# Routing one-hots of a graph and mixture-of-experts kernel: all on VectorE, one tile per instruction, and the gather list signalled ahead of the rest

**Profiler page.** How to read it: one execution, slowest core, us unless ns; L and a number is a source line. 1 busy time by engine, 2 the same in 40 slices (tenths; PEclk the granted TensorE clock), 3 DMA queues, 4 the chain that set the end, 5 groups by cost and what they waited for, 6 DMA issues and landing times.

```text
span 889.1 us, 20367 instructions
## 1 busy us (share of the span) xinstructions
PE 728.2 (82%) x6801; PEld 595.0 (67%) x6802; DVE 538.8 (61%) x1577; ACT 392.6 (44%) x730; POOL 333.3 (37%) x381
## 2 busy tenths in 40 slices
PE   0599989999999999684785129999999999999910
PEld 0598746666678888541385118999999899998810
DVE  6923787777778787378956934444444444444347
ACT  0772544444445555367744004444444444445500
POOL 1000027666667777342000561344334433343110
PEclk9999999999999999877555559999999999999965
DMA  8980235545457777691251000111111111111057
GB/s 283 386 278 1 90 131 153 167 140 152 159 172 245 230 236 229 230 332 50 86 193 59 0 24 25 49 49 47 47 48 52 47 47 52 48 48 44 20 191 266
DMA packets 60831, 113.44 MB, mean 128 GB/s; under 512 B 6835, under 2 KB 39895, under 8 KB 60378
## 3 DMA queue, kind: packets, MB, share of 16 engines
q1 hardware_dynamic: 47542, 76.82, 25.5%
q0 software_dynamic: 13056, 35.67, 12.7%
q10 hardware_dynamic: 164, 0.05, 0.0%
HBM read 87.02 MB, written 25.50 MB: 127 GB/s over the span
## 4 chain that ended last, share of the span: by engine, by line
PE 70%; DVE 15%; DMA 4%; POOL 4%; ACT 3%; issue 3%; SPq 0%; DVEq 0%; POOLq 0%; ACTq 0%
PE ph L1059 17%; PE ph L924 12%; PE pa L1076 8%; PE ph L1076 8%; PE pa L896 6%; PE ph L837 5%; PE pb L946 3%; POOL R L574 2%; PE px L956 2%; PE pa L870 2%; PE pb L1012 2%; DMA A<-expert_rows 2%; PE px L1044 2%; DVE WALL L1154 1%; PE ph L908 1%
## 5 line engine op out<-in xcount | busy, mean ns | idle before, releaser
L524 POOL DMA_INDIRECT WALL<-message_table,route x160 | 170.3, 1064 | 112.7 <-DMA message_table<-WALL 43.3
L805 ACT ACTIVATE A<-ph,params,small 128x256 f32<-128x256 f32 (+1 forms) x256 | 122.0, 534 | 165.4 <-PE ph L1059 165.4
L1059 PE MATMUL ph<-A,WALL 128*128 128x256 f16 (+1 forms) x1536 | 189.3, 262 | 2.4 <-ACT A L792 1.3
L924 PE MATMUL ph<-WALL 128*128 128x160 f16 x1600 | 151.1, 232 | 4.0 <-ACT WALL L678 4.0
L1648 DVE TENSOR_SCALAR A<-A,small 128x1024 f16<-128x1024 f32 (+1 forms) x64 | 43.2, 685 | 183.3 <-ACT A L805 183.3
L1059 PEld LDWEIGHTS ph<-A,WALL 128*128 x1536 | 139.8, 98 | 20.7 <-issue 3.7
L924 PEld LDWEIGHTS ph<-WALL 128*128 128x128 f16 x1600 | 115.7, 97 | 48.6 <-issue 15.5
L678 ACT ACTIVATE WALL<-pa 128x500 f16<-128x500 f32 x128 | 75.1, 587 | 121.6 <-PE pa L896 121.4
L604 POOL DMA_INDIRECT expert_rows<-R,route x56 | 55.4, 989 | 172.0 <-DVE R L1634 163.0
L1076 PE MATMUL pa<-WALL,A 128*128 x672 | 91.8, 273 | 0.0
L1287 DVE TENSOR_SCALAR R<-WALL 128x500 f16<-128x500 f16 x256 | 91.4, 357 | 0.0
(11 more groups left out here) (306 smaller groups left out, 960.4 us busy)
## 6 DMA issues: line engine op xcount, KB each, us to landing
S<-in_L_ffn_W SPq DMA_DIRECT2D x32, 512.0 KB, 4.0
B<-in_L_ffn_W SPq DMA_DIRECT2D x12, 1024.0 KB, 9.5
w_parts<-WALL SPq DMA_DIRECT2D x16, 512.0 KB
WALL<-w_parts SPq DMA_DIRECT2D x2, 4096.0 KB, 14.6
WALL<-in_x SPq DMA_DIRECT2D x8, 768.0 KB, 7.9
A<-expert_rows SPq DMA_DIRECT2D x6, 1024.0 KB, 7.3
S<-in_L_ffn_W SPq DMA_DIRECT2D x4, 1024.0 KB, 8.9
message_table<-WALL SPq DMA_DIRECT2D x5, 640.0 KB, 3.5
```

The source lines that it names most:

```text
L524: pool.indirect_dma_start(out=GS[:, r, :], out_offset=None, in_=t_dram[:, :], in_offset=bass.IndirectOffsetOnAxis(ap=src_g[:, u * ROWS_G + ...
L805: last = act.activation(HF[:, c * SLOT_ROWS + h * w:c * SLOT_ROWS + (h + 1) * w], UP[:, c % 4, h * w:(h + 1) * w], ACT.Gelu, bias=params[: ...
L924: mm = pe.matmul(Z[i][:, m, 0:COLS], TT[:, t, v * D + m * P:v * D + (m + 1) * P], ACH[i][:, t, :], start=(t == 0 and v == 0), stop=(t == N ...
L1059: last = pe.matmul(UP[:, c % 4, h * rows:(h + 1) * rows], w[:, ds(e, 1), k, c * P:(c + 1) * P].rearrange("p a h -> p (a h)"), XT16[i][:, v ...
```

**Old kernel.**

| what | value |
|---|---|
| time, median of 3 (lowest to highest) | 890.58 us (888.68 to 890.89) |
| profiled execution, its own time | 890.89 us |
| its span in the profile | 889.1 us |
| busy: TensorE, VectorE, ScalarE, GpSimd | 728.2, 538.8, 392.6, 333.3 us |
| share of the chain that ended last: TensorE, VectorE, GpSimd | 70%, 15%, 4% |
| expert numbers on VectorE, from the start of the first to the end of the last instruction | 513.18 to 516.28 us |
| GpSimd's first copy of the gather list starts | 524.25 us |
| TensorE's first transposes of gathered tokens start | 529.59 us |

**Task.**

```python
x = x + gnn(layernorm(x), ...)
xt = layernorm(x)                                  # 3125 x 256
probs = softmax(xt @ Wr + br)                      # 3125 x 8
top_p, top_idx = top_k(probs, 2)
weights = top_p / top_p.sum(-1)
h = gelu(xn[e] @ W1[e] + b1[e])                    # hidden width 1024
y = h @ W2[e] + b2[e]
out = x + (weights * y[top_idx]).sum(1)
```

**Patch.** VectorE makes every one-hot, each with one instruction whose comparison value is a scalar per partition read from float32 `lane` or `tile_of`: per tile one of 128 and two of 56 elements. The float16 copies of both and GpSimd's share go. The list `gidx` has its own signal; `sidx` and then the expert numbers are worked out behind it, and a second signal follows them. GpSimd starts gathering on the first; TensorE, ScalarE, VectorE and GpSimd's scatters wait for the second.

```diff
@@ -567,14 +561,6 @@
 
 
             pool.wait_ge(s_tri, 4)
-            pool.wait_ge(s_lanes, 1)
-            ring_full(pool, s_xh_st)
-            for c in range(LO_DVE, 2 * NT // PART):
-                for n in range(c * PART, (c + 1) * PART):
-                    last = pool.tensor_scalar(LO[:, n, :], iota16, lane[:, n:n + 1], None, ALU.is_equal)
-                last.then_inc(s_lanes, 1)
-
-
             pool.wait_ge(s_routed, 1)
             ring_full(pool, s_xh_st)
 
@@ -616,6 +602,7 @@
                         scatter_y(n, b, i, n + ST + 1, first)
             for n in range(3):
                 gather_x(n, n % 2, n + 1, n < 2)
+            pool.wait_ge(s_routed, 2)
             turn(0, True, U)
             with pool.Fori(1, NB - 2) as b:
                 turn(b, False, U)
@@ -785,7 +772,7 @@
 
 
             act.activation(halfb, halfb, ACT.Gelu)
-            act.wait_ge(s_routed, 1)
+            act.wait_ge(s_routed, 2)
 
             def token_tile(n, i):
                 act.wait_ge(s_xgT, n + 1)
@@ -1025,14 +1012,12 @@
             for n in range(2 * NT):
                 if n % PART == 0:
                     pe.wait_ge(s_onehots, n // PART + 1)
-                    if n // PART >= LO_DVE:
-                        pe.wait_ge(s_lanes, 2 + n // PART - LO_DVE)
                 mm = pe.matmul(Q[2][:, 0:2 * SC].rearrange("p (v t) -> p v t", v=2), LO[:, n, :], V2[:, :, n, :],
                                start=(n == 0), stop=(n == 2 * NT - 1))
             mm.then_inc(s_perm, 1)
 
 
-            pe.wait_ge(s_routed, 1)
+            pe.wait_ge(s_routed, 2)
 
             def tokens_T(n, b, i):
                 for h in range(2):
@@ -1552,7 +1537,7 @@
             link(dve.tensor_tensor(SL, SL, TMP, ALU.add))
 
             link(dve.tensor_scalar(far, valid, -float(P * P * P), float(P * P * P), ALU.mult, ALU.add))
-            tile_of = rt(12).rearrange("p t e -> p (t e)")[:, 0:2 * NT]
+            tile_of = A[:, 22 * 256 + 64:22 * 256 + 64 + 2 * NT]
             posi = rt(13).rearrange("p t e -> p (t e)")[:, 0:2 * NT].bitcast(I32)
             pi2 = rt(14).rearrange("p t e -> p (t e)")[:, 0:2 * NT].bitcast(I32)
             for k, one in enumerate((O1, O2)):
@@ -1567,25 +1552,33 @@
             link(dve.tensor_copy(tile_of, pi2))
 
 
-            link(dve.tensor_copy(lt16[:, 0, :], lane))
-            link(dve.tensor_copy(lt16[:, 1, :], tile_of))
-
-
             ring_full(dve, s_xh_st)
 
-            dve.sem_inc(s_lanes, 1)
-            for c in range(2 * NT // PART):
-                r = slice(c * PART, (c + 1) * PART)
-                if c < LO_DVE:
-                    dve.tensor_tensor(LO[:, r, :], spread_to(lt16[:, 0, r], P),
-                                      iota16.rearrange("p (a n) -> p a n", a=1).to_broadcast([P, PART, P]), ALU.is_equal)
-                link(dve.tensor_tensor(V2[:, 1, r, :], spread_to(lt16[:, 1, r], SC),
-                                       iota16[:, 0:SC].rearrange("p (a n) -> p a n", a=1).to_broadcast([P, PART, SC]),
-                                       ALU.is_equal))
-                link(dve.tensor_tensor(V2[:, 0, r, :], V2[:, 1, r, :], spread_to(iota16[:, c * PART + 1:(c + 1) * PART + 1], SC),
-                                       ALU.mult))
-                dve.tensor_scalar(V2[:, 1, r, :], V2[:, 1, r, :], iota_p, None, ALU.mult).then_inc(s_onehots, 1)
-
+            for n in range(2 * NT):
+                dve.tensor_scalar(LO[:, n, :], iota16, lane[:, n:n + 1], None, ALU.is_equal)
+                dve.tensor_scalar(V2[:, 0, n, :], iota16[:, 0:SC], tile_of[:, n:n + 1], float(n + 1), ALU.is_equal, ALU.mult)
+                last = dve.tensor_scalar(V2[:, 1, n, :], iota16[:, 0:SC], tile_of[:, n:n + 1], iota_p, ALU.is_equal, ALU.mult)
+                if n % PART == PART - 1:
+                    last.then_inc(s_onehots, 1)
+
+            dve.wait_ge(s_perm, 1)
+            v1, lane_s = Q[2][:, 0:SC], Q[2][:, SC:2 * SC]
+            sf = [rt(16 + a).rearrange("p t e -> p (t e)")[:, 0:SC] for a in range(4)]
+            slot_id = A[:, 21 * 256 + 64:21 * 256 + 64 + SC]
+            filled, vi, vh, tok = sf
+            link(dve.tensor_scalar(filled, v1, 0.0, None, ALU.is_gt))
+            link(dve.tensor_scalar(vi.bitcast(I32), v1, -1.0, 0.0, ALU.add, ALU.max))
+            link(dve.tensor_scalar(vh.bitcast(I32), vi.bitcast(I32), 1, None, ALU.arith_shift_right))
+            link(dve.tensor_copy(tok, vh.bitcast(I32)))
+            link(dve.scalar_tensor_tensor(out=tok, in0=tok, scalar=float(P), in1=lane_s, op0=ALU.mult, op1=ALU.add))
+            dve.tensor_copy(gidx, tok).then_inc(s_routed, 1)
+            link(dve.tensor_scalar(vh.bitcast(I32), vi.bitcast(I32), 1, None, ALU.bitwise_and))
+            link(dve.tensor_copy(vi, vh.bitcast(I32)))
+            link(dve.scalar_tensor_tensor(out=vi, in0=tok, scalar=2.0, in1=vi, op0=ALU.mult, op1=ALU.add))
+            link(dve.tensor_tensor(vi, vi, slot_id, ALU.subtract))
+            link(dve.tensor_tensor(vi, vi, filled, ALU.mult))
+            link(dve.tensor_tensor(vi, vi, slot_id, ALU.add))
+            dve.tensor_copy(sidx, vi)
             ids = rt(18).rearrange("p t e -> p (t e)")[:, 0:SC]
             spare_ids = rt(19).rearrange("p t e -> p (t e)")[:, 0:SC]
             unit = iota[:, 0:SC]
@@ -1599,29 +1592,11 @@
             dve.tensor_scalar(records[:, :, 2:6], ids.rearrange("p (b r) -> p b r", r=4), float(E - 1), None, ALU.min)
             dve.tensor_scalar(records[:, 1:NB, 0:2], ids.rearrange("p (b r) -> p b r", r=4)[:, 0:NB - 1, 2:4],
                               float(E - 1), None, ALU.min)
-            dve.tensor_scalar(records[:, 0, 0:2], ids[:, 0:2], float(E - 1), None, ALU.min)
-            dve.wait_ge(s_perm, 1)
-            v1, lane_s = Q[2][:, 0:SC], Q[2][:, SC:2 * SC]
-            sf = [rt(16 + a).rearrange("p t e -> p (t e)")[:, 0:SC] for a in range(4)]
-            slot_id = A[:, 21 * 256 + 64:21 * 256 + 64 + SC]
-            filled, vi, vh, tok = sf
-            link(dve.tensor_scalar(filled, v1, 0.0, None, ALU.is_gt))
-            link(dve.tensor_scalar(vi.bitcast(I32), v1, -1.0, 0.0, ALU.add, ALU.max))
-            link(dve.tensor_scalar(vh.bitcast(I32), vi.bitcast(I32), 1, None, ALU.arith_shift_right))
-            link(dve.tensor_copy(tok, vh.bitcast(I32)))
-            link(dve.scalar_tensor_tensor(out=tok, in0=tok, scalar=float(P), in1=lane_s, op0=ALU.mult, op1=ALU.add))
-            dve.tensor_copy(gidx, tok)
-            link(dve.tensor_scalar(vh.bitcast(I32), vi.bitcast(I32), 1, None, ALU.bitwise_and))
-            link(dve.tensor_copy(vi, vh.bitcast(I32)))
-            link(dve.scalar_tensor_tensor(out=vi, in0=tok, scalar=2.0, in1=vi, op0=ALU.mult, op1=ALU.add))
-            link(dve.tensor_tensor(vi, vi, slot_id, ALU.subtract))
-            link(dve.tensor_tensor(vi, vi, filled, ALU.mult))
-            link(dve.tensor_tensor(vi, vi, slot_id, ALU.add))
-            dve.tensor_copy(sidx, vi).then_inc(s_routed, 1)
+            dve.tensor_scalar(records[:, 0, 0:2], ids[:, 0:2], float(E - 1), None, ALU.min).then_inc(s_routed, 1)
 
 
             dve.wait_ge(s_b2, 16)
-            dve.wait_ge(s_routed, 1)
+            dve.wait_ge(s_routed, 2)
 
             def result(n, es, b, i, first):
                 for h in range(2):
```

More of the change, by code:

```diff
@@ L21 @@
 PART = 10
-LO_DVE = 3
 SLOT_ROWS = 256
@@ L213, in build_gnn_moe @@
         V2 = A[:, 0:2 * NT * SC].bitcast(F16).rearrange("p (v t n) -> p v t n", v=2, n=SC)
-        lt16 = A[:, 22 * 256 + 64:22 * 256 + 64 + 2 * NT].bitcast(F16).rearrange("p (v t) -> p v t", v=2)
         wts = route[:, 0:2 * NT].rearrange("p (k t) -> p k t", k=2)
@@ L293, in build_gnn_moe @@
         s_b2 = sem("b2")
-        s_lanes = sem("lanes")
         s_xg = [sem(f"xg{i}") for i in range(4)]
@@ L358, in chunks_again @@
             body(CHUNKS - 1, 1, None)
-        def spread_to(v, n):
-            return v.rearrange("p (t a) -> p t a", a=1).to_broadcast([P, PART, n])
         def ring_full(engine, sems):
```

**Outcome.** The kernel needs nearly the same time, 0.47% more.

The changed kernel takes 894.55 us (median of 5 runs, 893.66 to 895.13), before 890.58 us (888.68 to 890.89): a ratio of 1.0047, with a 95% interval of 1.0032 to 1.0061, that is 2.8 to 5.4 us slower.

What follows compares the result with a forecast made beforehand. GpSimd's 20 matrices (20.13 us) were taken to bound the stretch. VectorE's longer series costs some 1.75 us, the earlier signal returns 1.55: about 0.2 us later, leaned slightly upward to 891.2 us, range 887.9 to 894.4.

Steps and rivals of the forecast that it cites:

- The path: One-hot stretch: a longer VectorE series replaces GpSimd's as what TensorE's last matmuls await, starting them some 1.75 us later.
- The sum for one tile: VectorE's one-hots: 0.162 + 2 x 0.143 = 0.448 us a tile, 22.4 us for 50 tiles, starting at about 499.3.
- The adverse case: VectorE's 56-element one-hots: if the second scalar per partition costs 0.06 us more, the kernel ends near 894 us.
- a lean of 0.4 us: Two-operation 56-element one-hots, not in the rows: a second scalar can only be dearer, so forecast a little above the sum.
- The early signal: GpSimd may gather from the end of the gather list, ahead of the scatter list: 1.55 us sooner.
- The expert numbers behind the list: About 3.1 us moved behind the gather list; second signal about 4.7 us after the first, hidden by the 5.4 us gather.

**Why the prediction was wrong.**

The prediction was 891.2 us, close to break-even; the kernel took 894.55 us, 2.8 to 5.4 us more than before. The main cause of the loss is the length of VectorE's series of one-hots. In the kernel before, GpSimd made 20 of the 50 matrices `LO` beside VectorE, and TensorE's last matmuls started 21.18 us after the cast that writes the slot tiles; with all 150 instructions on VectorE they start after 25.92 us. About 3 us of these 4.74 are one operand: the third instruction of each tile reads a second scalar per partition, and with a constant in its place the kernel took 890.01 us, as before. The earlier signal gives 1.47 us back, and the first gathered tokens reach TensorE 3.18 us later, counted from that cast. The path was forecast rightly: TensorE's last matmuls now wait for VectorE's last one-hot. Its length was not: the prediction's times put these matmuls 22.9 us behind the cast, 3.0 us too early.

- **The sum for one tile was too small, and it is the step that failed.** The prediction put a tile at 0.162 us for the 128-element instruction and twice 0.143 us for the two of 56 elements, together 0.448 us, and 50 tiles at 22.4 us. It measured 0.511 us and 25.5 us. The price of a 128-element and of a one-scalar 56-element instruction was right: with a constant in place of the partition's number in the third instruction, a tile took 0.450 us. As it stands the third instruction is 0.061 us dearer, because it reads a second scalar per partition. The series of the kernel before from which the sizes were read, one-hots of 128 and 500 elements in the graph stage, had one such scalar in each instruction.
- **That the second scalar is the cause was tried both ways.** Taking it out of the third instruction made a tile 0.061 us shorter, and the kernel took 890.01 us, no different from before (ratio 0.9997, interval 0.9987 to 1.0006); that kernel leaves the slot's row out of the sums and so gathers other tokens, as many and as fast. Giving the second instruction one as well made a tile 0.060 us longer, and the kernel took 896.92 us. 50 times 0.061 is 3.05 us, and the stretch lost 3.18 us with the second scalar and 0.17 us without it.
- **The adverse case was named, and was the true one.** The prediction said that a second scalar costing 0.06 us more would end the kernel near 894 us; it costs 0.061 and the kernel took 894.55 us. It gave no row from which the 0.06 was taken, so that it came so close is luck. An operand without a price, on which 50 instructions depended, went into the sum as nothing and into the forecast as a lean of 0.4 us.
- **The early signal was right in size.** Signalling the gather list ahead of the scatter list was put at 1.55 us. From TensorE's last matmuls to GpSimd's first copy took 4.14 us before and 2.67 us after, 1.47 less.
- **The expert numbers behind the list do hide.** The prediction moved their 3.1 us behind the gather list and held that the first gather covers them. The second signal came with an instruction that ended at 531.42 us, and the first transposes started at 532.30, released by the gather: it hides with 0.9 us to spare. With the new one-hots and the old order the kernel took 896.87 us, so the order is no part of the loss: behind a series that ends on VectorE, expert numbers ahead of the list stand in the way of the sums, and GpSimd's copy, counted from TensorE's last matmuls, came 3.16 us later than in the changed kernel.
- **What the prediction did not see is that the order alone pays more than the early signal.** With GpSimd's share kept and only the order changed, the kernel took 887.68 us (ratio 0.9969, interval 0.9958 to 0.9980), and the stretch was 2.27 us shorter. GpSimd's series shrank from 20.13 to 19.36 us, since the expert numbers no longer ran beside it: one of its instructions took 1.35 us beside VectorE's comparison of 128 x 896 float32 elements and 0.59 us without it. That series set the end of the stretch. The change took the series away and could not collect this.

The Trainium skill (VectorE: DVE Perf Modes, "The TRN2 errata") gives a VectorE instruction from SBUF to SBUF 58 cycles and the elements over the mode's factor, at 0.96 GHz; for 56 elements at a factor of four that is an estimate of 75 ns. The trace does not agree: 144 ns lay between starts with one scalar per partition, and 204 to 205 with two. The Trainium skill says itself in that section that the row comes out too low for a single copy, and it has no term for a scalar there. Its advice against many small tiles, which each pay a fixed cost, holds here: 56 elements cost nearly what 128 do (0.144 against 0.163 us).

The Trainium skill (SBUF — State Buffer, "SBUF: two separate sides") has VectorE and GpSimd share a pair of ports that one of them holds for a whole instruction, VectorE where it has two inputs in SBUF, among other cases. The one GpSimd instruction that took 1.35 us instead of 0.59 began while VectorE was in such an instruction, and beside the reduction that followed on VectorE, with one input, the next took 0.60 us; that agrees. No run here separates the port from another cause.

**What to carry to other kernels.**

When a long series of small instructions is moved onto the critical path, price one instruction of exactly its form, operands included: a constant and a scalar per partition are not the same price, and 0.06 us times 50 was nearly the whole loss here. When a change has two parts, look at each alone: the reordering alone was worth 2.27 us in the stretch (1.8 to 3.7 us in the time), and the new one-hots alone cost 6.31 us in it (896.87 us in the time). Work that can wait belongs behind the signal that others wait for, and it can also slow an engine that works beside it. Before work is taken from an engine that bounds a stretch, look whether its instructions are slow by themselves or only beside another engine's.

**What the runs showed of the hardware that was not expected.**

- A second scalar per partition costs VectorE 0.060 to 0.061 us in each instruction of 56 float16 elements, whichever of two buffers it came from; a constant in its place costs nothing that shows (0.144 us between starts with a constant as the second operand, close to the 0.143 that a line through the one-operation instructions of 128 and 500 elements gives).
- Moving 3.1 us of VectorE's float32 work out of GpSimd's series made 20 GpSimd instructions of unchanged form 0.77 us faster together, 0.75 of it in the one that had stood beside VectorE's 1.08 us comparison.
- GpSimd's series before looks slow mostly for what ran beside it. While VectorE made its own one-hots, with instructions of 0.37 to 1.49 us, the first ten of GpSimd's 20 instructions took 0.92 to 2.46 us each, 13.6 us together; the last six, with VectorE idle, took 0.60 us each. The first of the 20 on the timeline, and the last six as a group (shortest, median and longest in ns):

```profile
499.74 1.49 DVE L1580 TENSOR_TENSOR R<-A 128x1280 f16<-128x1280 f16 x1 [0.17 <-DVE A L1571]
499.83 2.46 POOL L574 TENSOR_SCALAR R<-A 128x128 f16<-128x128 f16 x1 [61.09 <-DVEq L1576]
...
L574 POOL TENSOR_SCALAR R<-A x6: 599/602/603, 516.5 to 519.4; 128x128 f16<-128x128 f16 x6
```

Twenty at 0.60 us are an estimate of 12 us, against the 20.13 us that bounded the stretch. No run took VectorE's work away from beside the first ten, and what GpSimd's share would take beside the new one-hots was not tried.
